# Layer norm outputs on ScalarE as Identity with scale and bias, gamma and residual folded on VectorE, all four orders laid out anew

**Profiler page.** How to read it: one execution, slowest core, us unless ns; L and a number is a source line. 1 busy time by engine, 2 the same in 40 slices (tenths; PEclk the granted TensorE clock), 3 DMA queues, 4 the chain that set the end, 5 groups by cost and what they waited for, 6 DMA issues and landing times.

```text
span 2013.5 us, 39348 instructions
## 1 busy us (share of the span) xinstructions
PE 1801.9 (89%) x14232; PEld 1722.4 (86%) x14232; DVE 1583.5 (79%) x4714; ACT 1408.0 (70%) x3123; POOL 303.8 (15%) x187
## 2 busy tenths in 40 slices
PE   2798999999999999999999999999999999998855
PEld 2698989899898988989898898989889898988845
DVE  7668878797887879788887978788787878978634
ACT  2578778686877768687776868678686867868512
POOL 2001112020211202021110201112020211202020
PEclk6799999999999999999999999999999999999967
DMA  5000000000000000000000000000000000000000
GB/s 146 11 1 12 1 22 1 22 1 1 22 2 22 1 22 1 2 22 1 22 1 22 1 2 22 1 22 1 22 1 1 22 1 22 2 12 1 1 11 11
DMA packets 22637, 26.11 MB, mean 13 GB/s; under 512 B 1072, under 2 KB 21424, under 8 KB 22320
## 3 DMA queue, kind: packets, MB, share of 16 engines
q1 hardware_dynamic: 22448, 23.60, 3.9%
HBM read 15.21 MB, written 8.39 MB: 12 GB/s over the span
## 4 chain that ended last, share of the span: by engine, by line
PE 43%; DVE 31%; ACT 13%; issue 9%; POOL 3%; DMA 0%; SPq 0%; POOLq 0%; DVEq 0%; ACTq 0%
PE bank L782 30%; DVE PT_low L1278 5%; PE bank L826 4%; DVE bn_b L1380 3%; PE bank L887 3%; DVE work L1402 3%; ACT GP L462 3%; PE bank L972 3%; ACT GP L454 3%; DVE VH_low L1302 2%; ACT PT_high L470 2%; POOL rstd_b L366 2%; DVE hT_low L1302 2%; PE bank L851 1%; DVE low_top L1259 1%
## 5 line engine op out<-in xcount | busy, mean ns | idle before, releaser
L782 PE MATMUL bank<-VH_high,PT_high 128*128 128x256 f32 x1280 | 383.1, 299 | 7.6 <-DVE PT_low L1278 6.8
L782 PE MATMUL bank<-VH_low,PT_high 128*128 128x256 f32 x1280 | 363.6, 284 | 0.0
L782 PE MATMUL bank<-VH_high,PT_low 128*128 128x256 f32 x1280 | 362.8, 283 | 0.0
L470 ACT ACTIVATE PT_high<-bank 128x512 fp32r<-128x512 f32 x448 | 269.2, 602 | 121.1 <-PE bank L826 74.9
L462 ACT ACTIVATE GP<-GP,shift 128x512 f32<-128x512 f32 x448 | 321.6, 720 | 36.3 <-DVE shift L1262 35.3
L1278 DVE TENSOR_TENSOR PT_low<-bank,PT_high 128x512 fp32r<-128x512 f32 x448 | 304.1, 682 | 30.3 <-ACT PT_high L470 29.1
L1251 DVE CUSTOM_DVE_ANT_0 GP<-bank,mask 128x512 f32<-128x512 f32 x448 | 293.0, 685 | 3.9 <-issue 2.9
L826 PE MATMUL bank<-ident,GP 128*128 128x128 f32 x1792 | 270.9, 281 | 24.1 <-ACT GP L462 23.0
L782 PEld LDWEIGHTS bank<-VH_high,PT_high 128*128 128x128 f32 x1280 | 249.2, 195 | 20.0 <-DVE PT_low L1278 14.9
L887 PE MATMUL bank<-ident,work 128*128 128x128 f32 x1152 | 174.6, 290 | 84.8 <-DVE work L1402 62.6
L782 PEld LDWEIGHTS bank<-VH_low,PT_high 128*128 128x128 f32 x1280 | 248.8, 194 | 0.6
(11 more groups left out here) (160 smaller groups left out, 4899.1 us busy)
## 6 DMA issues: line engine op xcount, KB each, us to landing
work<-in_x SPq DMA_DIRECT2D x16, 512.0 KB, 4.9
out_x<-work SPq DMA_DIRECT2D x16, 512.0 KB, 3.2
work<-in_adj SPq DMA_DIRECT2D x1, 1024.0 KB, 5.7
GP<-in_L_gnn_W_heads SPq DMA_DIRECT2D x2, 512.0 KB, 7.2
work<-in_L_gnn_a_heads SPq DMA_DIRECT2D x1, 1024.0 KB, 9.6
GP<-in_L_gnn_W_out SPq DMA_DIRECT2D x1, 1024.0 KB, 11.6
work<-in_L_gnn_W SPq DMA_DIRECT2D x1, 512.0 KB, 12.3
work<-in_L_gnn_w SPq DMA_DIRECT2D x2, 256.0 KB, 9.2
```

The costliest lines, as they stand in the source:

```text
L470: act.activation(PT[0][:, i % T_RING, :, :], T_bank[i % T_RING][:, :] .rearrange("p (j n) -> p j n", n=P), ACT.Copy).then_inc(high_done, 1)
L782: mm = pe.matmul(dst, left(a), right(b), start=first and m == 0, stop=last and m == 2)
```

**Timings so far.**

- time, median of 3 runs: 2016.95 us (2015.89 to 2017.45)
- profiled execution: 2015.3 us, its span 2013.5 us
- TensorE matmuls busy: 1801.9 us, 89% of the span
- VectorE busy: 1583.5 us, 79%
- ScalarE busy: 1408.0 us, 70%
- GpSimd busy: 303.8 us, 15%
- chain that ended last, by engine: PE 43%, DVE 31%, ACT 13%, issue 9%, POOL 3%

**Computes.**

```python
x = _layernorm(x + _L0_gnn_ref(...))   # attention, one head: concat(attention @ h, h), h = x @ W (256 -> 128)
x = _layernorm(x + _L1_gnn_ref(...))   # four heads, then one output head (O1), then elu and a two-layer FFN:
    ...
    y = ffn + out
    return (y - mu) / jnp.sqrt(var + LN_EPS) * ln_gamma + ln_beta
x = _layernorm(x + _L2_gnn_ref(...))   # deg * (x @ Wi.T + b) + adj @ (x @ Wj.T)
x = _layernorm(x + _L3_gnn_ref(...))   # attention, one head
# every attention: softmax over masked leaky(f1_i + f2_j), times V
```

**Change tried.**

`norm_out` of ln0, ln1o, ln2 and ln3 moves from VectorE (subtract the mean, multiply by rstd, four instructions) to ScalarE (Identity with rstd as scale and -mean*rstd as bias, four instructions). VectorE computes that bias in a new small step, `norm_shift`. Of ln1, VectorE's `norm_out` becomes `centre`, which subtracts the mean and multiplies by gamma; GpSimd's `times_gamma` goes; and `residual` multiplies by rstd while it adds x1b, in four instructions in place of one. The steps that read the outputs wait on ScalarE's semaphores. The order of the steps on TensorE, ScalarE, VectorE and GpSimd is laid out anew throughout.

```diff
 # GpSimd
-            def times_gamma(n):
-                pool.wait_ge(dve_b, DVE_B.at(n, "ln1_out"))
-                pool.tensor_tensor(eb, eb, all_rows(gamma), ALU.mult).then_inc(pool_b, 1)
...
 # ScalarE
+            def norm_out(name, n, src, dst):
+
+                s, steps, tally, done = (("a", dve_a, DVE_A, act_a) if name == "ln0" else
+                                         ("b", dve_b, DVE_B, act_b))
+                if name == "ln0" and kind(n) in A_KINDS:
+                    act.wait_ge(pool_a, POOL_A.at(n, "x1b"))
+                act.wait_ge(steps, tally.at(n, f"{name}_shift"))
+                for i in range(NI):
+                    last = act.activation(dst[:, i, :], src[:, i, :], ACT.Identity, bias=minus_mean[s][:, i:i + 1],
+                                          scale=norm[s][3][:, i:i + 1])
+                last.then_inc(done, 1)
...
 # ScalarE's order, middle of a pass (ln1o) and end of a pass (ln0, ln3)
                     v_head(n, 3, 1)
-                    exp("H2", n, 3)
+                if b:
+                    norm_out("ln1o", n, xb, xb)
...
+                if b:
+                    norm_out("ln2", n, xb, xb)
+                if a:
                     elu_parts("H3", n, 3)
...
                 if a:
                     leaky("O1", n, 2)
+                if pre:
+                    norm_out("ln0", n, x0, x1)
+                if a:
+                    exp("O1", n, 0)
                     leaky("O1", n, 3)
-                    exp("O1", n, 0)
                     exp("O1", n, 1)
                     exp("O1", n, 2)
                     exp("O1", n, 3)
+                if b:
+                    norm_out("ln3", n, xb, eb)
...
 # TensorE
             def x1_turn(n, c):
-                pe.wait_ge(dve_a, DVE_A.at(n - 1, "ln0_out"))
+                pe.wait_ge(act_a, ACT_A.at(n - 1, "ln0_out"))
                 transposed(free_a, pe_a, n, ("x1T", c), x1, c)
...
 # VectorE
-            def norm_out(name, n, src, dst):
+            def norm_shift(name, n):
+
                 (_, mv, _, rs), steps, tally, rsteps, rtally = counts(name)
-                if name == "ln0" and kind(n) in A_KINDS:
-                    dve.wait_ge(pool_a, POOL_A.at(n, "x1b"))
                 dve.wait_ge(rsteps, rtally.at(n, name))
+                dve.scalar_tensor_tensor(minus_mean["a" if name == "ln0" else "b"][:, :], mv[:, :, 0], -1.0, rs[:, :],
+                                         ALU.mult, ALU.mult).then_inc(steps, 1)
+
+            def centre(n):
+
+                mv = norm["b"][1]
+                dve.wait_ge(dve_b, DVE_B.at(n, "ln1_aggr"))
                 for i in range(NI):
-                    last = dve.tensor_scalar(dst[:, i, :], src[:, i, :], mv[:, i, 0:1], rs[:, i:i + 1],
-                                             ALU.subtract, ALU.mult)
-                last.then_inc(steps, 1)
+                    last = dve.scalar_tensor_tensor(eb[:, i, :], hb[:, i, :], mv[:, i, 0:1], gamma[:, :],
+                                                    ALU.subtract, ALU.mult)
+                last.then_inc(dve_b, 1)
...
             def residual(n):
-                dve.wait_ge(pool_b, POOL_B.at(n, "xg"))
+
+                rs = norm["b"][3]
+                dve.wait_ge(dve_b, DVE_B.at(n, "ln1_centre"))
+                dve.wait_ge(pool_b, POOL_B.at(n, "ln1"))
                 dve.wait_ge(pool_a, POOL_A.at(n - 1, "x1b"))
-                dve.tensor_tensor(xb, eb, x1b, ALU.add).then_inc(dve_b, 1)
+                if kind(n - 1) in B_KINDS:
+                    dve.wait_ge(act_b, ACT_B.at(n - 1, "ln3_out"))
+                for i in range(NI):
+                    last = dve.scalar_tensor_tensor(xb[:, i, :], eb[:, i, :], rs[:, i:i + 1], x1b[:, i, :],
+                                                    ALU.mult, ALU.add)
+                last.then_inc(dve_b, 1)
...
 # VectorE's order, end of a pass
                     evacuate("L3", n, 0)
+                if a:
+                    mask_max("O1", n, 2)
+                if b:
                     low("L3", n, 2)
-                if a:
-                    mask_max("O1", n, 2)
+                if pre:
+                    norm_aggr("ln0", n)
                 if b:
                     evacuate("L3", n, 1)
+                if pre:
+                    norm_var("ln0", n)
+                if b:
                     low("L3", n, 3)
                 if a:
                     mask_max("O1", n, 3)
                 if pre:
-                    norm_var("ln0", n)
+                    norm_shift("ln0", n)
+                if a:
+                    shifts("O1", n)
                 if b:
                     evacuate("L3", n, 2)
-                if a:
-                    shifts("O1", n)
-                if b:
                     evacuate("L3", n, 3)
                     norm_stats("ln3", n, xb)
                     norm_aggr("ln3", n)
                     norm_var("ln3", n)
-                if pre:
-                    norm_out("ln0", n, x0, x1)
-                if b:
-                    norm_out("ln3", n, xb, eb)
+                    norm_shift("ln3", n)
+                if a:
+                    row_tile_low(n, "VO", 3, VH[1], 0)
```

More of the change, by code:

```diff
@@ L66 @@
 ELU_UNITS = Tally(**{k: [(s, i) for s in stages_of(k) if s in ELU for i in range(NI)] for k in KINDS})
-NEXT = {"x0T", "f0", "V0", "x0sum", "ln0"} | {f"ln0_{s}" for s in ("stats", "aggr", "var", "out")}
+NEXT = {"x0T", "f0", "V0", "x0sum", "ln0"} | {f"ln0_{s}" for s in ("stats", "aggr", "var", "shift", "out")}
 def in_turn(stream, *steps):
@@ L116 @@
 POOL_B = in_turn(
-    "B", "ob", ("glo", 0), ("glo", 1), "ln1", "xg", "ln1o", "xb", "ln2", "ln3")
+    "B", "ob", ("glo", 0), ("glo", 1), "ln1", "ln1o", "xb", "ln2", "ln3")
 X_LOADS = Tally(pre=["x"], first=["x"], loop=["x"])
@@ L198, in graph_net_kernel @@
                     sb(f"rstd_{s}", [P, NI])) for s in "ab"}
+        minus_mean = {s: sb(f"minus_mean_{s}", [P, NI]) for s in "ab"}
         bank = [ctx.enter_context(nc.psum_tensor(f"bank{k}", [P, N], f32)) for k in range(8)]
@@ L414, in body @@
                 if b:
+                    rstd_b("ln1o", n)
+                    message_bias(n)
                     rstd_b("ln2", n)
@@ L549, in body @@
                     high("O1", n - 1, 0)
+                    high("O1", n - 1, 1)
                 if a:
@@ L584, in body @@
                     high("H0", n, 0)
+                    exp("H0", n, 2)
                     leaky("H0", n, 3)
-                    high("H0", n, 1)
                 if b:
@@ L589, in body @@
                 if a:
-                    exp("H0", n, 2)
+                    v_head(n, 1, 0)
+                    high("H0", n, 1)
                     exp("H0", n, 3)
                     leaky("H1", n, 0)
-                    v_head(n, 1, 0)
                     high("H0", n, 2)
+                    v_head(n, 1, 1)
                 if b:
@@ L639, in body @@
                 if a:
-                    high("H2", n, 1)
-                    leaky("H3", n, 0)
+                    high("H2", n, 2)
+                if pre and k != "pre":
+                    x0_turn(n, 1)
                 if b:
@@ L644, in body @@
                 if a:
+                    leaky("H3", n, 0)
                     t_head(n, 1, 0)
-                    high("H2", n, 2)
-                if pre and k != "pre":
-                    x0_turn(n, 1)
-                if a:
-                    leaky("H3", n, 1)
                 if b:
@@ L653, in body @@
                 if a:
-                    leaky("H3", n, 2)
                     t_head(n, 1, 1)
+                    leaky("H3", n, 1)
                     elu_parts("H2", n, 0)
                     high("H2", n, 3)
+                    leaky("H3", n, 2)
                 if pre:
                     v_first(n, 0)
+                    v_first(n, 1)
                 if a:
+                    leaky("H3", n, 3)
+                if b:
+                    tile_b(n, "mj", 0, VB[0])
+                if a:
+                    elu_parts("H2", n, 1)
                     exp("H3", n, 0)
-                    leaky("H3", n, 3)
-                    elu_parts("H2", n, 1)
                     exp("H3", n, 1)
                 if b:
-                    tile_b(n, "mj", 0, VB[0])
+                    tile_b(n, "mj", 1, VB[0])
                 if pre:
-                    v_first(n, 1)
+                    leaky("L0", n, 0)
+                if a:
+                    high("H3", n, 0)
+                if pre:
+                    leaky("L0", n, 1)
                 if a:
                     elu_parts("H2", n, 2)
-                    high("H3", n, 0)
-                if b:
-                    tile_b(n, "mj", 1, VB[0])
+                    high("H3", n, 1)
+                if pre:
+                    leaky("L0", n, 2)
                 if a:
@@ L677, in body @@
                     exp("H3", n, 3)
-                    high("H3", n, 1)
                 if pre:
-                    leaky("L0", n, 0)
```

(165 more changed lines are left out.)

158 lines of the change are left out of this document (66 added, 92 removed), and 20 rows, old and new, of tables (ACT_A, DVE_A, DVE_B, PE_A).

**Estimate beforehand.** The prediction took TensorE to bound the steady loop, so only its idle time could be gained: some 1.8 us in each of 15 passes (27 us) plus 5 us at the end, 2017 - 32 = 1985 us, range 1955 to 2018 us.

**Outcome.** Change in run time: +0.45%.

The changed kernel took 2025.65 us (median of 6 runs, 2022.47 to 2026.98), against 2016.86 us for the kernel before (6 runs): a ratio of 1.0045, 95% interval 1.0032 to 1.0058. It is slower by 0.45%; predicted was 1985 us, faster by 1.6%. The profiled execution has a span of 2025.2 us, 11.7 us more than before.

A forecast was written before the change was run, and what follows sets the result against it.

The forecast's parts named there:

- the sum: Whole kernel: some 1.8 us in each of 15 passes is 27 us, plus 5 us at the end; 2017 - 32 = 1985 us.
- The wait of x1 for ln0's output: Seam of two passes: TensorE's turn of x1 waits 2.7 us once a pass for VectorE's ln0 output; expected to go.
- The price the prediction named: Seam, on ScalarE: ln0's four instructions of some 0.4 us stand before the first exponential that TensorE also needs.
- TensorE sets the pace: Steady loop: in a pass of 118 us TensorE's matmuls are busy 111.2 us, VectorE 98.3 and ScalarE 88.7.
- only its idle time counts: Steady loop: a shorter VectorE list is worth only what it takes out of TensorE's 6.8 us idle time per pass.
- the clock of the seam (0.93): Seam of two passes: granted clock 0.93 in a 23 us stretch holding 3.3 us of TensorE's idle time.
- The way to the other side: At ln1o, busy ScalarE delays TensorE's high parts; 1.4 us lost in 15 passes, 2035 us; chance of slower 0.17.
- ScalarE's instruction: Norm outputs on ScalarE: 0.38 us for 256 columns by the nearest row, about 6.4 us gained per pass.
- The 5 us at the end: Last passes: GpSimd's 2.4 us of gamma leave the chain from ln1 to ln1o, perhaps 5 us once.

**Why the prediction was wrong.**

**The main cause.** The seam is where one pass of the loop ends and the next begins; there TensorE turns the four tiles of O1, the second layer's output head, and ScalarE writes each tile's high part and VectorE its low part for the products behind it. ln3's output, four ScalarE instructions of 2.06 us in all, was put at the end of ScalarE's list for a pass, ahead of the high part of O1's first tile. The output feeds only the store; the high part feeds VectorE's low part, and that one TensorE, which waited up to 2.9 us there in every pass. With ln3's output alone back on VectorE the kernel took 1984.17 us, against 2025.65 us with it on ScalarE and 2016 us before the change. With one of its four tiles left on ScalarE and nothing else touched it took 1992.19 us, and that wait fell from 33.4 to 15.5 us in twelve passes. So the outcome hangs on this one output: it costs 41 us, and the rest of the change is 1.6% faster than the kernel before.

**What failed: the sum counted one of two outputs at the seam.** The prediction set the wait that goes (2.7 us a pass for ln0's output) against what ln0's output on ScalarE puts ahead of O1's first exponential, and wrote down a gain of 1.8 us a pass. It put the price of ln3's output at the seam at nothing. It had the line of the diff that places that output behind O1's last exponential, but did not ask what ScalarE does next, which is the first step of the next pass, the high part that starts the chain from ScalarE over VectorE to TensorE. In the kernel before, the high part followed the last exponential at once. The pass became 0.3 us longer (1402.9 to 1406.4 us in twelve).

**The wait of x1 for ln0's output goes: right.** TensorE waited 2.7 us a pass for it before, and in the changed kernel x1's turn follows O1's first turn without a wait. With ln3's output on VectorE in both, ln0's output on ScalarE gave 1984.17 us and on VectorE 2004.99 us, so this part of the change is worth 20.8 us, some 1.4 us in each of 15 passes. The price the prediction named is there too: O1's first turn waits 1.9 us for the exponential behind ln0's output, in place of 0.6 us.

**TensorE sets the pace: right; only its idle time counts: not quite.** The prediction held that a shorter list of another engine is worth only what it takes out of TensorE's idle time. VectorE shed 93 us of work and ScalarE took on 118 us; neither number appears in the time. With the outputs of ln1o and ln2 on VectorE or on ScalarE, and the other two on VectorE, the kernels took 2005.35 and 2004.99 us. If added work on ScalarE cost time wherever it stood, the kernel with ln3's output moved a few steps later in ScalarE's list would have stayed at 2026 us; it took 1998.94 us. But TensorE's busy time is not fixed. Taking ln3's output off ScalarE shortened twelve passes by 36.3 us: 22.0 us of TensorE's idle time (86.9 to 64.9 us) and 14.3 us of its busy time for the same matmuls (1319.55 to 1305.23 us). In the changed kernel the granted clock stood at 0.50, its lower level of 1.2 GHz, in a part of each of the twelve seams, 68 us in all, and with ln3's output on VectorE in five of them, 34 us. The prediction saw the clock of the seam (0.93) and gave it no price. What lets the clock fall at one seam and not at the next was not tried.

**The way to the other side was the right kind at the wrong place.** It expected ScalarE to hand TensorE its high parts later where ln1o is written, since ScalarE was busiest there. ln1o's output made TensorE wait at most 0.4 us. A share of busy time did not find the place; ScalarE's list beside TensorE's list did. Its 2035 us is not what its terms add up to, either: 1.4 us in 15 passes on top of 2017 us is 2038 us, or 2033 us with the 5 us gained at the end.

**ScalarE's instruction was undersized.** It was priced at 0.38 us by a copy out of PSUM with no scale or bias per row. It lasts 0.59 us, and four in a row take 2.06 us, not 1.5. (Sixteen of 0.38 us are 6.1 us a pass, where 6.4 was written; ScalarE's busy time rose by 118.1 us, 7.4 us for each of the 16 images.) The Trainium skill, "ScalarE: Activation LUTs", section "What ACT_TABLE_LOAD costs", gives 186 ns and 0.833 ns an element, some 93 ns more for each operand that is a column of values, and an overlap of about 93 ns between instructions back to back; an estimate by it is 585 ns for one (256 elements, two columns) and 2.06 us for four, and this trace agrees (592 ns, 2.06 us). VectorE's split residual and the centring are 0.48 us an instruction, against 0.41 us for the output that they replace.

**The 5 us at the end did not come.** The prediction added them for GpSimd's gamma, which leaves the chain of the last passes. What follows the twelve passes took 268.8 us, against 266.3 us before. With all four outputs back on VectorE and gamma still folded it took 262.1 us, so some of the gain may be there; gamma alone was not tried.

**Two terms that the sum left out.** The new order alone, with all outputs on VectorE and gamma folded, took 2005.35 us, 0.5% less than the kernel before. A wait of 1.9 us a pass for the low part of the heads (22.9 us in twelve passes) is gone with it, but others took its place: TensorE's idle time in twelve passes is 85.3 us, against 80.3 before, and what is shorter is its busy time (1322.56 to 1308.59 us for the same matmuls). Which step of the new order does that stays open. And in the changed kernel the start-up before the first product with the adjacency matrix grew by 5.4 us. It was the same in the kernel with ln3's output on VectorE (233.1 us), so it is not that output; with all four outputs on VectorE it was 230.7 us. Its cause was not tried by itself.

**What to carry to other kernels.**

When an output moves to another engine, look at what that engine does right behind it, across the end of the loop body too: an output that only a store reads belongs behind the step that starts the next chain, whatever the engine's share of busy time. Here 2 us of such work ahead of one evacuation cost 41 us of 2025, while the same kind of work in the middle of the pass cost nothing that shows (2004.99 us on ScalarE, 2005.35 us on VectorE). If it is put later, look at who reuses its buffer: with the output later on ScalarE that engine waited up to 2.2 us for the later store, and the kernel took 1998.94 us, against 1984.17 us with the output on the other engine.

**What the runs showed of the hardware.**

Back to back, four ScalarE instructions with a scale and a bias column take 2.06 us for 128x256 float32 elements each, against 1.38 us for the same output on VectorE. Moving work to ScalarE made the output itself half as long again, and was still worth 20.8 us where VectorE's list was the later one (ln0).

Removing 1.5 us of waiting a pass shortened the pass by 2.3 us: TensorE was idle for 1.5 us less, and its busy time for the same matmuls was 0.8 us shorter, while its granted clock stood at the lower level (1.2 GHz) for 41 us of twelve passes in place of 68. At one seam, the turn of O1 behind a wait of 2.94 us took 1.09 us for four transposes in the changed kernel, and most of the 128x256 matmuls behind it 0.41 us, at a granted clock of 0.50. In the run with one tile of ln3's output the turn shown here took 0.63 us behind a wait of 1.43 us, and most of the matmuls behind it 0.28 us, at 1.00:

```profile
976.45 0.63 PE L840 MATMUL bank<-ident,GP 128*128 128x128 f32 x4 [1.43 <-DVE PT_low L1293]
```

The length of that wait does not decide it alone: the same kernel had the lower clock in eight of the twelve seams, and none of its waits there was longer than 1.5 us for the low part and 1.9 us for an exponential.
